# Two one-hot tables gathered in the first step and three in the last, in a DLRM tower on one core

## The chip, the core and the metric

One core of a Trainium2 chip runs the whole kernel. The metric is the time of one execution on the device in microseconds (us), the median over several runs. TensorE (PE) multiplies, VectorE (DVE) and ScalarE (ACT) work elementwise, GpSimd (POOL) issues the indirect DMAs, SyncE (SP) issues the ordinary ones.

## The reference

Each of 2048 samples has a dense vector of 128 numbers and 26 ids, one for each of 26 tables with rows of 128. The 27 vectors of a sample are multiplied pair by pair, and the 351 products, with the dense vector, go through three layers. All in float32.

```python
e = jnp.stack([tbl_0[ids[:, 0]], ..., tbl_25[ids[:, 25]]], axis=1)      # 2048 x 26 x 128
all_emb = jnp.concatenate([bottom[:, None, :], e], axis=1)              # 2048 x 27 x 128
gram = jnp.einsum('bfd,bgd->bfg', all_emb, all_emb)
z = gram[:, triu_i, triu_j]                                             # 351 pairs
h = jnp.concatenate([z, bottom], axis=1)
h = jnp.maximum(h @ W_top1 + b_top1, 0.0)                               # 479 -> 512
h = jnp.maximum(h @ W_top2 + b_top2, 0.0)                               # 512 -> 256
y = h @ W_top3                                                          # 256 -> 1
```

Nine of the tables are small: five with 1250 rows, four with 1000 (features 0, 20, 21 and 25). The other 17 have 1000 to 125000 rows.

## The kernel before

The batch goes in 16 tiles of 128 samples, two tiles (slots 0 and 1) to a step, in 8 steps. The order on every engine is written by hand, with a semaphore for each kind of hand-over.

**The 17 gathered tables.** GpSimd issues one indirect DMA for each table and tile (L247): 128 rows of 512 bytes into `emb`, 34 a step. They go in groups of four tables, the last group of one. From step 1 on, the gathers of a group wait until TensorE has transposed that group of the step before (L245). TensorE transposes a group with the identity matrix (`transpose_group`, L276) into a bank of PSUM, and ScalarE copies it into `embT` (`copy_out`, L380).

**The nine one-hot tables.** They are loaded once into SBUF, in blocks of 125 rows, in four staging buffers, so that the fifth load waits for the first buffer and so on (L200 to L203). ScalarE rounds each table to a shorter format (`round_table`, L402) and VectorE subtracts what it rounded to (`split_lo`, L477); both parts stay. For each step and table, VectorE compares the 256 ids of the step with the row numbers (`make_onehot`, L464), and TensorE multiplies both parts of each block with the one-hot (`read_table`, L266): 2 x 10 matmuls of 256 columns for a table of 1250 rows, 2 x 8 for one of 1000. The result is both tiles' vectors, transposed already. In step 0, the preparation of the tables lies between the one-hots: VectorE makes the one-hot and then the low part for each table in turn (L504 to L506), and ScalarE rounds table m + 2 after it has copied out table m (L404 to L408). There are two buffers for one-hots, so the one-hot of table m waits for the read of table m - 2. SP reloads the 256 ids of a table, spread over all partitions (128 KB), once the one-hot of the step before is made.

**One step on TensorE.** Results pass through a ring of three banks (`RING`, L44 to L46), each bank written once its last content has been copied out: read 0, the pairs' transposes of the tile before, read 1, the h1 products of the tile before, read 2; five times a group of slot 0 and a read (3 to 7); read 8 (feature 25); groups 0 and 1 of slot 1; gram of slot 0; group 2; h2 products of the tile before; pairs' transposes; group 3; first two h1 products of slot 0 (`h1_begin`); group 4 (one transpose); the last two (`h1_end`); gram of slot 1; h2 products. A gram is 128 small products of 27 x 27, a sample each (L287). It waits until the copies of its tile's features are done. The steps are a loop on TensorE, with `If(step != 0)` around what belongs to the tile before; the other engines' programs are written out. The first table read waits for the low parts of two tables: its wait at L260 is for `max(m + 1, 2)`.

## Time and profile before

| | |
|---|---|
| median of 3 runs | 391.09 us (387.84 to 393.04) |
| the profiled execution | 391.81 us, of which the span from first to last instruction 390.0 us |
| mean granted TensorE clock in it | 0.981 of full speed |
| TensorE matmuls busy | 345.9 us (89% of the span) |
| TensorE weight loads busy | 324.1 us (83%) |
| VectorE busy | 228.7 us (59%) |
| ScalarE busy | 149.1 us (38%) |
| GpSimd busy | 263.1 us (67%) |
| moved by DMA | 35.68 MB, mean 91 GB/s |

Busy time of an engine is not time in which it bounds the kernel: matmuls overlap one another, and what matters at each place is which wait ends last. A row of the groups of instructions gives their number, busy time, mean ns of one, and the idle time ahead of them with what ended it. A row of a time line gives start and duration in us, engine, line, operation, output and inputs, how many were merged (x4), and in brackets the idle time just before. Starts count from the first instruction.

### The profile page before, as it was taken

To read this page: it belongs to the slowest core of one execution; us is meant where nothing else is said; L and a number is where in the kernel's file an instruction comes from. 1 tells how busy PE (TensorE), PEld (TensorE's weight loads), DVE (VectorE), ACT (ScalarE), POOL (GpSimd) and SP (SyncE) were. 2 spreads that over 40 slices of the span, in tenths; PEclk is the share of its full clock that TensorE was granted. 3 is DMA by queue.
4 is the path that set the end of the run, shared out by engine and by line. 5 is a ranking of instruction groups with operands and counts; after the bars stand their busy time and mean duration, and the time that the engine had idled before them with its cause. 6 is when DMAs were issued, how large, how long until landed. Compare 5 with 4: busy or idle time off the path is not lost.

```text
span 390.0 us, 14155 instructions
## 1 busy us (share of the span) xinstructions
PE 345.9 (89%) x6369; PEld 324.1 (83%) x6369; DVE 228.7 (59%) x150; ACT 149.1 (38%) x291; POOL 263.1 (67%) x278
## 2 busy tenths in 40 slices
PE   0368648799999999999999999999999999999996
PEld 0368637699789997899889997899889997899885
DVE  4589723168545694359645694359546694359321
ACT  2155424034342444235342444234342444234442
POOL 5777877777777777777777777777777677760000
PEclk9999976899999999999999999999999999999999
DMA  7999952223421342223431333223321342220000
GB/s 171 232 221 233 265 150 69 61 71 98 104 74 50 92 106 76 74 61 106 103 74 54 92 104 73 75 67 102 100 75 54 88 105 56 61 61 0 0 0 3
DMA packets 24550, 35.68 MB, mean 91 GB/s; under 512 B 6404, under 2 KB 18580, under 8 KB 24536
## 3 DMA queue, kind: packets, MB, share of 16 engines
q0 software_dynamic: 8704, 17.84, 18.8%
q1 hardware_dynamic: 15832, 17.67, 18.0%
q8 instruction: 7, 0.11, 0.1%
q14 instruction: 7, 0.06, 0.0%
HBM read 35.48 MB, written 0.01 MB: 91 GB/s over the span
## 4 chain that ended last, share of the span: by engine, by line
PE 76%; DVE 10%; issue 7%; ACT 4%; DMA 2%; SPq 0%; DVEq 0%
PE ring L266 35%; PE gram_ps L287 14%; PE mlp_ps L303 11%; DVE onehot L464 6%; PE ring L276 5%; PE mlp_ps L329 5%; PE mlp_ps L299 4%; PE ring L295 2%; DVE gramT L486 2%; DVE table_lo L477 2%; DMA staged<-tbl 2%; ACT embT L380 2%; ACT pairs L388 1%; ACT gramT L385 1%; ACT embT L397 0%
## 5 line engine op out<-in xcount | busy, mean ns | idle before, releaser
L247 POOL DMA_INDIRECT emb<-tbl,ids_sb x272 | 262.4, 965 | 85.8 <-issue 76.8
L464 DVE TENSOR_TENSOR onehot<-oh_ids_sb,row_ids_ps 125x2560 fp32r<-125x2560 int32 (+1 forms) x72 | 185.1, 2581 | 51.0 <-PE ring L266 42.3
L266 PE MATMUL ring<-onehot,table_hi 125*128 125x256 f32 x656 | 169.0, 296 | 25.1 <-DVE table_lo L477 22.9
L266 PE MATMUL ring<-onehot,table_lo 125*128 125x256 f32 x656 | 161.7, 285 | 0.0
L266 PEld LDWEIGHTS ring<-onehot,table_hi 125*128 125x128 f32 x656 | 126.7, 193 | 29.9 <-issue 23.0
L380 ACT COPY embT<-ring 128x256 f32<-128x256 f32 (+2 forms) x152 | 93.9, 676 | 148.0 <-PE ring L266 117.5
L266 PEld LDWEIGHTS ring<-onehot,table_lo 125*128 125x128 f32 x656 | 127.1, 194 | 0.2
L486 DVE STREAM_TRANSPOSE gramT<-gram_ps 128x864 f32<-128x864 f32 x16 | 17.3, 1082 | 89.2 <-PE gram_ps L287 89.2
L287 PE MATMUL gram_ps<-embT 128*27 128x27 f32 x4096 | 52.7, 195 | 11.7 <-issue 6.7
L287 PEld LDWEIGHTS gram_ps<-embT 128*27 128x27 f32 x4096 | 44.5, 105 | 21.0 <-issue 18.9
L303 PE MATMUL mlp_ps<-pairsT,w1z_sb 117*128 117x128 f32 x384 | 51.3, 277 | 0.1
L303 PEld LDWEIGHTS mlp_ps<-pairsT,w1z_sb 117*128 117x128 f32 x384 | 47.3, 194 | 0.3 <-ACT pairsT L380 0.3
L276 PE MATMUL ring<-ident,emb 128*128 128x128 f32 x272 | 42.9, 278 | 0.1
L393 ACT ACTIVATE h_sb<-mlp_ps,b_sb 128x128 f32<-128x128 f32 x64 | 23.5, 367 | 29.1 <-PE mlp_ps L303 29.1
L276 PEld LDWEIGHTS ring<-ident,emb 128*128 128x128 f32 x272 | 32.2, 144 | 0.3
L329 PE MATMUL mlp_ps<-w_sb,h_sb 128*128 128x256 f32 x128 | 31.9, 393 | 0.0
L329 PEld LDWEIGHTS mlp_ps<-w_sb,h_sb 128*128 128x128 f32 x128 | 23.7, 195 | 2.9
L299 PE MATMUL mlp_ps<-botT,w1b_sb 128*128 128x128 f32 x128 | 23.0, 283 | 0.0
L385 ACT COPY gramT<-gramT 128x169 f32<-128x169 f32 x16 | 5.5, 345 | 41.0 <-DVE gramT L486 40.6
L299 PEld LDWEIGHTS mlp_ps<-botT,w1b_sb 128*128 128x128 f32 x128 | 18.6, 195 | 0.0
L491 DVE TENSOR_TENSOR h_sb<-mlp_ps,b_sb 128x256 f32<-128x256 f32 x16 | 6.8, 424 | 15.8 <-PE mlp_ps L329 15.8
L402 ACT CAST table_hi<-staged 125x1280 fp32r<-125x1280 f32 (+1 forms) x9 | 10.7, 1189 | 9.3 <-DMA staged<-tbl 9.3
(23 smaller groups left out, 64.2 us busy)
## 6 DMA issues: line engine op xcount, KB each, us to landing
oh_ids_sb<-oh_ids SPq DMA_DIRECT2D x72, 128.0 KB, 3.1
emb<-tbl,ids_sb POOLq DMA_INDIRECT x272
staged<-tbl SPq DMA_DIRECT2D x5, 560.0 KB
staged<-tbl SPq DMA_DIRECT2D x4, 448.0 KB
botT<-bottom SPq DMA_DIRECT2D x16, 64.0 KB, 2.1
w1z_sb<-w_pairs SPq DMA_DIRECT2D x1, 702.0 KB
w_sb<-w SPq DMA_DIRECT2D x1, 512.0 KB
staged<-tbl SPq DMA_DIRECT2D x5, 65.0 KB
```

The lines of the kernel that those rows point to most:

```text
L247: pool.indirect_dma_start(out=emb[:, slot, row, :], out_offset=None, in_=tables[row], in_offset=bass.IndirectOffsetOnAxis(ap=ids_sb[:, ste ...
L266: last = pe.matmul(out, part[:, OH_AT[m] + b, :], onehot[m % 2][:, b, :], start=(b == 0 and part is table_hi), stop=(b == n - 1 and part i ...
L276: last = pe.transpose(ring[bank_of(entry)][:, i, :], emb[:, slot, row, :], ident[:, :])
L287: last = pe.matmul(gram_ps[s * QUAD:s * QUAD + N_FEAT, q, 0:N_FEAT], e, e, start=True, stop=True)
L299: pe.matmul(mlp_ps[n % 2][:, 0:P], w1b_sb[:, n * P:(n + 1) * P], botT[:, slot, :], start=True, stop=False)
L303: last = pe.matmul(mlp_ps[n % 2][:, 0:P], w1z_sb[:, k, n * P:(n + 1) * P], pairsT[:, k, :], start=False, stop=(k == KT - 1))
L329: last = pe.matmul(mlp_ps[0][:, 0:H2], h1_sb[:, k, :], w2_sb[:, k, :], start=(k == 0), stop=(k == NT1 - 1))
L380: nc.scalar.copy(out, src).then_inc(s_free, 1)
L393: nc.scalar.activation(h1_sb[:, n, :], mlp_ps[n % 2][:, 0:P], ACT.Relu, bias=b1_sb[:, n:n + 1]).then_inc(s_h1, 1)
L402: nc.scalar.copy(table_hi[:, OH_AT[m]:OH_AT[m] + n, :], staged[m % STAGES][:, 0:n, :]).then_inc(s_hi, 1)
L464: made_it = nc.vector.tensor_tensor(out=onehot[m % 2][:, 0:n, :], in0=oh_ids_sb[0:ROWS_PER_BLOCK, m, :].unsqueeze(1).to_broadcast([ROWS_PE ...
L486: nc.vector.transpose(gramT[:, 0:N_FEAT, 0:QUAD], gram_ps[:, :, 0:N_FEAT].rearrange("p q g -> p g q")).then_inc(s_gT, 1)
```

## The change

In step 0 the one-hot tables 7 and 8 (features 21 and 25), and in step 7 the tables 6, 7 and 8 (20, 21 and 25), are gathered by GpSimd instead of read. Each gathered table needs two indirect DMAs (a tile each) into a new buffer `late_emb`, and two transposes on TensorE instead of 16 matmuls; ScalarE's copy out of the bank is as before. The gathers of step 0 stand between those of slot 0 and slot 1; those of step 7 are issued at the ends of steps 1, 2 and 3, a table each. One-hots and id loads of those tables and steps are left out; the tables are still loaded and split in step 0, as steps 1 to 6 read them. TensorE chooses between read and transposes with conditions inside its loop, for tables 6, 7 and 8. The count of `s_oh` gets one more per step: the first table adds two, so that the first read waits for the low part of table 0 alone. The third h1 product of slot 0 goes ahead of the transposes of slot 1's group 4, and ScalarE's third relu ahead of that group's copy.

```diff
@@ -21,7 +21,9 @@
 BLOCK_KINDS = sorted(set(OH_BLOCKS))
 STAGES = 4
 GATHERED = [f for f in range(N_TABLES) if f not in ONE_HOT]
-LAST_GATHERED = 0
+
+FIRST_LATE, LAST_LATE = 2, 3
+LAST_GATHERED = max(FIRST_LATE, LAST_LATE)
 SLOTS = [-1] + GATHERED + OH
 N_ROWS = 1 + len(GATHERED)
 GROUP = 4
@@ -53,6 +55,11 @@
     return [(f - 1, f) for f in range(1 + j * GROUP, min(1 + (j + 1) * GROUP, N_ROWS))]
 
 
+def late_tables(step):
+
+    return range(NOH - {0: FIRST_LATE, STEPS - 1: LAST_LATE}.get(step, 0), NOH)
+
+
 def bank_of(entry):
     return RING.index(entry) % BANKS
 
@@ -105,7 +112,7 @@
             return ctx.enter_context(nc.semaphore(name))
 
         NG = len(GATHERED)
-        ids_sb = sb("ids_sb", [P, TILES, NG], mybir.dt.uint32)
+        ids_sb = sb("ids_sb", [P, TILES, NG + LAST_GATHERED], mybir.dt.uint32)
         botT = sb("botT", [D, PAIR, P])
         emb = sb("emb", [P, PAIR, NG, D])
         embT = sb("embT", [D, PAIR, P, FPAD])
@@ -125,6 +132,7 @@
         ident = sb("ident", [P, P])
         oh_ids_sb = sb("oh_ids_sb", [P, NOH, MB], mybir.dt.int32)
         row_ids_sb = sb("row_ids_sb", [ROWS_PER_BLOCK, len(BLOCK_KINDS), MAX_BLOCKS])
+        late_emb = sb("late_emb", [P, LAST_GATHERED, PAIR, D])
         staged = [sb(f"staged{i}", [ROWS_PER_BLOCK, MAX_BLOCKS, D]) for i in range(STAGES)]
         table_hi = sb("table_hi", [ROWS_PER_BLOCK, sum(OH_BLOCKS), D], fp32r)
         table_lo = sb("table_lo", [ROWS_PER_BLOCK, sum(OH_BLOCKS), D], fp32r)
@@ -146,6 +154,7 @@
         s_id0 = sem("ident_zeroed")
         s_ident = sem("ident_ready")
         s_emb = [[sem(f"gathered_{s}_{j}") for j in range(GROUPS)] for s in range(PAIR)]
+        s_late = {m: sem(f"late_gathered_{m}") for m in range(NOH - LAST_GATHERED, NOH)}
         s_hi = sem("table_hi_ready")
         s_oh = sem("onehot_ready")
         s_fill = sem("ring_filled")
@@ -166,9 +175,11 @@
         def made(step, m):
 
 
+
+
             if step == 0 or m > 1:
-                return NOH * step + m + 1
-            return NOH * step + 2 - m
+                return (NOH + 1) * step + m + 2
+            return (NOH + 1) * step + (3 if m == 0 else 1)
 
         block = ctx.enter_context(nc.Block())
 
@@ -182,8 +193,9 @@
                 sp.dma_start(oh_ids_sb[:, m, :], oh_ids[step:step + 1, m, :].to_broadcast([P, MB])).then_inc(s_oh_ids[m], 16)
 
             def reload_oh_ids(step, m):
-                if step < STEPS:
-                    sp.wait_ge(s_oh, made(step - 1, m))
+                if step < STEPS and m not in late_tables(step):
+                    if m not in late_tables(step - 1):
+                        sp.wait_ge(s_oh, made(step - 1, m))
                     load_oh_ids(step, m)
 
             def load_table(m):
@@ -196,10 +208,11 @@
             sp.dma_start(ids_sb[:, :, :], ids).then_inc(s_ids, 16)
             sp.dma_start(row_ids_sb[:, :, :], row_ids).then_inc(s_const, 16)
             for m in range(NOH):
-                load_oh_ids(0, m)
+                if m not in late_tables(0):
+                    load_oh_ids(0, m)
                 if m >= STAGES:
                     sp.wait_ge(s_hi, m - STAGES + 1)
-                    sp.wait_ge(s_oh, m - STAGES + 1)
+                    sp.wait_ge(s_oh, made(0, m - STAGES))
                 load_table(m)
                 if m == 2:
                     for slot in range(PAIR):
@@ -237,6 +250,14 @@
             pool.wait_ge(s_id0, 1)
             pool.affine_select(out=ident[:, :], in_=ident[:, :], compare_op=ALU.not_equal, fill=1.0,
                                base=0, pattern=[[-1, P]], channel_multiplier=1).then_inc(s_ident, 1)
+            def gather_late(step, m):
+                for slot in range(PAIR):
+                    row = len(GATHERED) + m - (NOH - LAST_GATHERED)
+                    pool.indirect_dma_start(
+                        out=late_emb[:, m - (NOH - LAST_GATHERED), slot, :], out_offset=None, in_=tables[row],
+                        in_offset=bass.IndirectOffsetOnAxis(ap=ids_sb[:, step * PAIR + slot, row:row + 1], axis=0),
+                    ).then_inc(s_late[m], 16)
+
             pool.wait_ge(s_ids, 16)
             for step in range(STEPS):
                 for slot in range(PAIR):
@@ -248,6 +269,15 @@
                                 out=emb[:, slot, row, :], out_offset=None, in_=tables[row],
                                 in_offset=bass.IndirectOffsetOnAxis(ap=ids_sb[:, step * PAIR + slot, row:row + 1], axis=0),
                             ).then_inc(s_emb[slot][j], 16)
+                    if step == 0 and slot == 0:
+                        for m in late_tables(0):
+                            gather_late(0, m)
+                late = late_tables(STEPS - 1)
+                if 0 < step <= len(late):
+                    if step == 1:
+
+                        pool.wait_ge(s_fill, filled(0, ("A", NOH - 1)))
+                    gather_late(STEPS - 1, late[step - 1])
 
         @block.tensor
         def _(pe):
@@ -257,7 +287,7 @@
             def read_table(step, m):
 
                 entry = ("A", m)
-                pe.wait_ge(s_oh, NOH * step + max(m + 1, 2))
+                pe.wait_ge(s_oh, (NOH + 1) * step + m + 2)
                 wait_bank(step, entry)
                 out = ring[bank_of(entry)][:, 0:PAIR, :].rearrange("p s b -> p (s b)")
                 n = OH_BLOCKS[m]
@@ -267,6 +297,30 @@
                                          start=(b == 0 and part is table_hi), stop=(b == n - 1 and part is table_lo))
                 last.then_inc(s_fill, 1)
 
+            def transpose_late(step, m, count):
+                entry = ("A", m)
+                pe.wait_ge(s_late[m], count)
+                wait_bank(step, entry)
+                for slot in range(PAIR):
+                    last = pe.transpose(ring[bank_of(entry)][:, slot, :], late_emb[:, m - (NOH - LAST_GATHERED), slot, :], ident[:, :])
+                last.then_inc(s_fill, 1)
+
+            def table_or_late(step, m):
+
+                in_first, in_last = m in late_tables(0), m in late_tables(STEPS - 1)
+                with ExitStack() as conditions:
+                    if in_first:
+                        conditions.enter_context(pe.If(step != 0))
+                    if in_last:
+                        conditions.enter_context(pe.If(step != STEPS - 1))
+                    read_table(step, m)
+                if in_first:
+                    with pe.If(step == 0):
+                        transpose_late(step, m, 16 * PAIR)
+                if in_last:
+                    with pe.If(step == STEPS - 1):
+                        transpose_late(step, m, 16 * PAIR * (2 if in_first else 1))
+
             def transpose_group(step, slot, j):
                 entry = ("T", slot, j)
                 rows = group_features(j)
@@ -313,11 +367,14 @@
                 h1_pairs(0)
                 h1_pairs(1)
 
+            def h1_next(step, slot, n):
+                pe.wait_ge(s_h1, H1_FROM + NT1 * (step * PAIR + slot) + n - 1)
+                h1_bottom(step, slot, n)
+                h1_pairs(n)
+
             def h1_end(step, slot):
                 for n in range(2, NT1):
-                    pe.wait_ge(s_h1, H1_FROM + NT1 * (step * PAIR + slot) + n - 1)
-                    h1_bottom(step, slot, n)
-                    h1_pairs(n)
+                    h1_next(step, slot, n)
 
             def h2_products(step, slot):
                 t = step * PAIR + slot
@@ -341,8 +398,8 @@
                 read_table(step, 2)
                 for j in range(GROUPS):
                     transpose_group(step, 0, j)
-                    read_table(step, 3 + j)
-                read_table(step, 8)
+                    table_or_late(step, 3 + j)
+                table_or_late(step, 8)
                 transpose_group(step, 1, 0)
                 transpose_group(step, 1, 1)
                 gram(step, 0)
@@ -353,8 +410,9 @@
                 transpose_pairs(step, 0)
                 transpose_group(step, 1, 3)
                 h1_begin(step, 0)
+                h1_next(step, 0, 2)
                 transpose_group(step, 1, 4)
-                h1_end(step, 0)
+                h1_next(step, 0, 3)
                 gram(step, 1)
                 h2_products(step, 0)
             transpose_pairs(STEPS - 1, 1)
@@ -436,8 +494,8 @@
                     act.wait_ge(s_w, 16 * 6)
                 h1_relu(step, 0, 0)
                 h1_relu(step, 0, 1)
+                h1_relu(step, 0, 2)
                 copy_out(step, ("T", 1, 4))
-                h1_relu(step, 0, 2)
                 h1_relu(step, 0, 3)
 
             round_table(0)
@@ -455,7 +513,7 @@
         def _(dve):
             def make_onehot(step, m):
                 n = OH_BLOCKS[m]
-                dve.wait_ge(s_oh_ids[m], 16 * (step + 1))
+                dve.wait_ge(s_oh_ids[m], 16 * (step + (0 if m in late_tables(0) else 1)))
                 if m >= 2:
                     dve.wait_ge(s_fill, filled(step, ("A", m - 2)))
                 elif step > 0:
@@ -467,7 +525,7 @@
                     in1=rows.unsqueeze(2).to_broadcast([ROWS_PER_BLOCK, n, MB]),
                     op=ALU.is_equal)
                 if step > 0:
-                    made_it.then_inc(s_oh, 1)
+                    made_it.then_inc(s_oh, 2 if m == 0 else 1)
 
             def split_lo(m):
 
@@ -475,7 +533,7 @@
                 dve.wait_ge(s_tab[m % STAGES], 32 * (m // STAGES + 1))
                 dve.wait_ge(s_hi, m + 1)
                 nc.vector.tensor_tensor(out=table_lo[:, OH_AT[m]:OH_AT[m] + n, :], in0=staged[m % STAGES][:, 0:n, :],
-                                        in1=table_hi[:, OH_AT[m]:OH_AT[m] + n, :].bitcast(fp32), op=ALU.subtract).then_inc(s_oh, 1)
+                                        in1=table_hi[:, OH_AT[m]:OH_AT[m] + n, :].bitcast(fp32), op=ALU.subtract).then_inc(s_oh, 2 if m == 0 else 1)
 
             def transpose_gram(step, slot):
                 t = step * PAIR + slot
@@ -502,12 +560,13 @@
             nc.vector.tensor_copy(row_ids_ps[0:ROWS_PER_BLOCK, :, 0:MAX_BLOCKS], row_ids_sb[:, :, :]).then_inc(s_const_ps, 1)
             dve.wait_ge(s_const_ps, 1)
             for m in range(NOH):
-                make_onehot(0, m)
+                if m not in late_tables(0):
+                    make_onehot(0, m)
                 split_lo(m)
             dve.wait_ge(s_w, 16 * 6)
             for step in range(STEPS):
                 if step > 0:
-                    for m in range(2, NOH):
+                    for m in range(2, late_tables(step).start):
                         make_onehot(step, m)
                 if step + 1 < STEPS:
                     make_onehot(step + 1, 1)
```

## Rows read from the trace of the kernel before

**Rows 1.** Groups by line: count, busy us, mean ns; idle before, releasers

```profile
L247 POOL DMA_INDIRECT emb<-tbl,ids_sb x272 | 262.4, 965 | 85.8 <-issue 76.8 <-PE ring L276 4.8 <-DMA ids_sb<-ids 1.8
L266 PE MATMUL ring<-onehot,table_hi 125*128 125x256 f32 x656 | 169.0, 296 | 25.1 <-DVE table_lo L477 22.9 <-DVE onehot L464 1.6 <-ACT embT L380 0.2
```

**Rows 2.** Time line of TensorE, steps 1, 4 and 7: grams and slot 1's group 3

```profile
103.56 3.81 PE L287 MATMUL gram_ps<-embT 128*27 128x27 f32 x256
...
242.20 0.60 PE L276 MATMUL ring<-ident,emb 128*128 128x128 f32 x4
...
366.62 2.33 PE L287 MATMUL gram_ps<-embT 128*27 128x27 f32 x256
...
371.68 0.60 PE L276 MATMUL ring<-ident,emb 128*128 128x128 f32 x4
...
375.89 2.34 PE L287 MATMUL gram_ps<-embT 128*27 128x27 f32 x256
```

**Rows 3.** Time line of GpSimd: gathers 1, 28, 29 and 272 of 272

```profile
3.22 1.10 POOL L247 DMA_INDIRECT emb<-tbl,ids_sb  x1 [1.75 <-DMA ids_sb<-ids]
...
40.86 0.94 POOL L247 DMA_INDIRECT emb<-tbl,ids_sb  x1 [0.30 <-issue]
42.11 1.78 POOL L247 DMA_INDIRECT emb<-tbl,ids_sb  x1 [0.30 <-issue]
...
348.74 0.94 POOL L247 DMA_INDIRECT emb<-tbl,ids_sb  x1 [0.30 <-issue]
```

**Rows 4.** Stretch 26 to 40 us: busy us (count), granted clock, DMA share, GB/s

```profile
26.00:40.00 14.00, 10.97 (x87) 10.04 (x86) 14.00 (x9) 7.82 (x11) 11.26 (x10) 1.00 1.05 232
```

**Rows 5.** Time line of step 0: subtracts, first read, third one-hot, last rounding

```profile
10.10 1.49 DVE L477 TENSOR_TENSOR table_lo<-staged,table_hi 125x1280 fp32r<-125x1280 f32 x1 [0.97 <-ACT table_hi L402]
...
15.86 0.58 PE L266 MATMUL ring<-onehot,table_hi 125*128 125x256 f32 x1 [15.86 <-DVE table_lo L477]
...
20.59 2.82 DVE L464 TENSOR_TENSOR onehot<-oh_ids_sb,row_ids_ps 125x2560 fp32r<-125x2560 int32 x1 [4.87 <-PE ring L266]
...
41.86 1.21 DVE L477 TENSOR_TENSOR table_lo<-staged,table_hi 125x1024 fp32r<-125x1024 f32 x1
...
42.96 1.05 ACT L402 CAST table_hi<-staged 125x1024 fp32r<-125x1024 f32 x1 [0.25 <-DMA staged<-tbl]
```

**Rows 6.** Tile botT (16 loads of 64 KB): issue to landing

```profile
DMA to landing us min/median/max: 1.9/2.1/10.7
```

**Rows 7.** Time line of TensorE: the first gram, with slot 1's groups ahead

```profile
48.54 1.04 PE L276 MATMUL ring<-ident,emb 128*128 128x128 f32 x8
49.61 1.61 PE L287 MATMUL gram_ps<-embT 128*27 128x27 f32 x108
53.22 2.00 PE L287 MATMUL gram_ps<-embT 128*27 128x27 f32 x128 [1.99 <-issue]
58.05 0.49 PE L287 MATMUL gram_ps<-embT 128*27 128x27 f32 x20 [2.83 <-issue]
```

**Rows 8.** Time line of ScalarE, step 7: the third relu of slot 0

```profile
375.10 0.37 ACT L393 ACTIVATE h_sb<-mlp_ps,b_sb 128x128 f32<-128x128 f32 x1 [0.35 <-PE mlp_ps L303]
```

**Rows 9.** Chain of waits in step 7, group 3 to the gram: start, us, what

```profile
358.67 0.44 PE ring L276 x4
...
361.14 2.28 DVE onehot L464
...
363.54 2.18 PE ring L266 x16
```

**Rows 10.** Chain of waits where step 4 begins

```profile
164.49 2.39 PE ring L266 x20
166.88 0.33 PE ring L295 x3
167.21 2.40 PE ring L266 x20
```

**Rows 11.** Waits by pair: us in total, times, longest

```profile
PEld ring L266 <- issue: 23.0, 16, 15.9
```

## The prediction

> **What bounds the kernel now.** I read the page's groups first, then the chain of waits, then the time line of each engine at the start and in the last step, because the diff touches only step 0, step 7 and what GpSimd issues in steps 1 to 3. The costliest group of TensorE is the table read, 656 matmuls for the high halves of the tables [rows 1] and as many for the low ones; they start 0.12 us apart (one 8-block read is 16 of them, 1.9 us). In the middle steps the chain of waits is TensorE back to back, a step every 43.8 us ((366.62 - 103.56) / 6, the first grams of steps 7 and 1 [rows 2]). GpSimd is the second engine to look at: 272 gathers of 0.94 us with 0.30 us of issue between them, and nearly all of its idle time is that issue [rows 1]. From the first gather at 3.22 to the last at 348.74 it hardly pauses [rows 3]. One gather each 1.25 us, 34 a step, is 42.5 us against the 43.8 us of a step: it is almost a second bound. Step 0 is different: DMA share 1.05 from 26 to 40 us [rows 4], VectorE preparing tables, TensorE waiting.
>
> **The first read.** Now it starts at 15.86, released by the second table's subtract [rows 5]. The first subtract ends at 10.10 + 1.49 = 11.59 [rows 5]; with its count of two the read may start at 11.7, 4.1 us earlier. The one-hot of table 2, which waits for that read and starts at 20.59 [rows 5], moves to 16.5, and with it each later pair of one-hot and subtract, as far as the tables are there. The tables are the doubt: ScalarE's rounding of the ninth waited for its DMA until 42.96 [rows 5], and the DMA engines were full. Asking earlier doesn't bring them earlier; only the two id loads that go (256 KB, at 232 GB/s 1.1 us [rows 4]) do. So the ninth table lands at about 41.8. ScalarE is in order, its round of that table (1.05) stands ahead of three copies (0.4 + 0.4 + 0.7), so feature 25 is copied out at 44.4, where the gram that waits for it starts at 49.61 now [rows 7]. Up to there 5 us are possible.
>
> **What is late next: the gathers of step 0.** Four gathers are put between slot 0's 17 and slot 1's 17. The transpose of slot 1's group 1 stands ahead of the first gram and needs the first 25 gathers now and 29 after the change. The 29th starts at 42.11 and takes 1.78, to 43.89 [rows 3]. Landing isn't shown for a gather; a 64 KB load lands 2.1 us after its issue [rows 6]. Lower end 0, upper end 10 us (10.7 is the longest landing of those same loads [rows 6], behind others in the full queue); I take 2.1, since gathers have their own queue and 1.25 us between them. So 46.0, four transposes, first gram at 46.2 against 49.61: **3.4 us gained**, less than the 5 above. The slow gathers of 1.78 are those that meet a subtract of VectorE (the one at 41.86 for the gather at 42.11 [rows 3, 5]); the number of subtracts stays nine, so I keep that delay (4.8 us by the 29th).
> The Trainium skill (SBUF — State Buffer, Who interferes with whom) says that a tensor_tensor with two SBUF inputs contends with GpSimd's reads, but it infers that descriptor writing is not held. By that inference the 29th gather would be in at 41.2 and the gain would be the 5 us of ScalarE's chain; the trace has 1.78 beside 0.94 and decides.
>
> The first gram pauses for 1.99 and 2.83 us with nothing awaited [rows 7], once, in step 0 alone: code that arrives for the first time. I leave both; so nothing more is gained in step 0. What each is worth is a rival below. The matmuls that go in step 0 (32, 3.8 us) lie under these waits and are not counted again.
>
> **Steps 1 to 6.** The same work; the loads of ids, the one-hots and waits of step 1 stay behind their old cover. Is GpSimd in time? Without any pause the p-th gather starts at 7.6 + 1.25 p (from 3.22, 1.249 apart, plus 5.6 us of stalls in step 0), and is usable 3.0 later. The closest place is group 3 of slot 1 in step 4: the number is 38 + 3 x 34 + 6 + 34 - 1 = 179 of the new order, 234.2, against 242.20 in the kernel before [rows 2]. So TensorE may run 8.0 us ahead there before it waits; it is 3.4 ahead. Cost 0 while that cover stands.
>
> **The moved h1 product and ScalarE copy.** Twice nothing: TensorE executes the third h1 product before the single transpose instead of after. ScalarE's copy of that transpose now stands behind relu 2, which runs at 375.10 [rows 8], so the copy ends near 375.8, just when the gram wants to start (375.89 [rows 2]). Bounds: 0, or the 0.4 us of that copy each step (3 us in all). I take 0.05 a step: **-0.4**.
>
> **The last step.** From the transpose of group 3 at 358.67 the chain runs through a read, a one-hot of 2.28 us that is waited for, another read and a copy, to the gram at 366.62 [rows 9]: 7.9 us. After: 48 matmuls (5.8 us) become six transposes (0.11 us apart), and the bound turns to ScalarE, which starts copies 0.42 us (2 features) or 0.58 us (4 features) apart and lets three banks go round. From 358.67: transposes done 359.1, copies of group 3, feature 20, group 4, features 21, 25 start at 359.1, 359.7, 360.1, 360.5 and 361.0 with each bank's turn, the last ends 361.65. Gram at 361.8: **4.8 us gained**. Bounds 4 (each copy waits a full hand-over) to 6 (only matmul time counts).
>
> **What GpSimd takes back.** A gram takes 3.81 us while gathers are issued and 2.33 in the last step of the kernel before, where none are left [rows 2]; the chain shows it resting once per 1.25 us. After, GpSimd issues 10 more gathers, 12.5 us less what it used to wait (about 2.7 us): the last starts at 7.6 + 1.25 x 282 = 359.8. The gram of slot 0 in step 7 begins at 361.8 - 3.4 = 358.4 and has gathers beside it until 360.7: **-0.8 us**. Its group 3 of slot 1 (gather 281) is usable at 361.6, wanted at 371.68 - 7.4 = 364.3 [rows 2]: no wait.
>
> **Sum.** 3.4 + 4.8 - 0.8 - 0.4 = 7.0 us off. The profiled execution took 391.81 (span 390.0), so 384.8; it was 0.7 above the median of 391.09, by which it is 384.1. I say 384.4.
>
> **Rivals.**
> *GpSimd becomes the bound.* If the first gram's pauses vanish with the new layout of the code, or the gathers land at once, TensorE runs ahead until it waits for gather 281 in step 7. For it: one gather each 1.25 us, and only 2.7 us of slack in eight steps. Group 3 of slot 1 then runs at 361.6 instead of 371.68, 10.1 us earlier, and nothing can be earlier: span 379.9, time 381 to 381.7. Against it: the pauses stand in code that has to be fetched in any case.
> *The start gives nothing.* The full DMA queues are the bound of step 0 to its end: the tables, the ids for step 1 and the code come when they did, and gathers land late (the upper end above). Then only step 7 counts: 4.8 - 1.2 = 3.6, time 387.5 to 388.2. For it: share 1.05 [rows 4]. Against it: what TensorE waits for in step 0 is VectorE's subtract, 22.9 us [rows 1], not DMA.
> *Slower: the conditions around the reads.* `table_or_late` puts ten conditional jumps into each step of TensorE's program, 80 in all, five skipped over in each middle step. Price from rows: from the read to the pairs' transposes and on, over two existing conditions, no time passes: 164.49 + 2.39 = 166.88, + 0.33 = 167.21 [rows 10]. The other bound: besides the first, 15 unexplained gaps before reads sum to 23.0 - 15.9 = 7.1 us [rows 11]; over the 32 existing jumps that is 0.22 each, for 80 17.8 us and a time of 402. It outweighs the gain from 0.09 us per jump, and is slower by 2% from 0.19. I take 0, since the rows that touch a jump show none, and reads 7 and 8 stand before a wait anyway.
> The Trainium skill (Advanced Engine Details and Errata, Control Flow Timing) gives a compare-and-branch about 0.108 us; 80 of them exposed would be 8.6 us by that page, an estimate, and the time 393. The trace's existing jumps don't agree, as they are hidden.
>
> **How the numbers follow.** Forecast (382.5 to 386) 0.44; GpSimd bound (380.5 to 382.5) 0.22; start gives nothing (386 to 389.5) 0.22; jumps 0.12, half of it within 2% and half slower than that. Two per cent, about what a measurement can tell here, is 7.8 us, so faster means under 383.3: the second case and half of the forecast's, 0.44. Slower by over 2%: 0.05. The rest 0.51. The range 380.5 to 389.0 leaves out the jumps and the tail.
>
> **What would show it.** First read at 11.7; first gram near 46.2, its releaser a gather or the transposes of slot 1; the first gram of step 1 at 100.2 instead of 103.56; steps 1 to 6 at 43.8 us; first gram of step 7 at 358.4; last gather near 359.8 without waits. Wrong: a step over 44 us (jumps), TensorE waiting ahead of L276 in steps 1 to 7 (GpSimd bound), a first gram at 48 or later (start gives nothing), or one without pauses.

## The result, and the profile after

Beside the kernel before, the changed kernel took 385.7 us (median of 20 runs, 384.32 to 388.07) against 389.2 us (20 runs, 386.28 to 393.04): 0.9% less by the medians. The ratio, which takes the runs near the fastest of each kernel, is 0.9943 (0.9921 to 0.9965). It is faster, by less than the 2% line. On another chip, beside 11 runs of the kernel before, it was 385.88 against 390.74, ratio 0.9877 (0.9833 to 0.9921). The forecast was 384.4 us and 1.7% less than 391.1.

The profiled execution has a span of 383.8 us against 390.0. The groups by line on its page, which answer to [rows 1]:

```profile
span 383.8 us, 14091 instructions
L268 POOL DMA_INDIRECT emb<-tbl,ids_sb x272 | 262.2, 964 | 84.4 <-issue 76.8
L296 PE MATMUL ring<-onehot,table_hi 125*128 125x256 f32 x616 | 159.3, 297 | 18.4 <-DVE table_lo L535 16.7
```

40 matmuls of each half are gone, and TensorE waits 16.7 us for subtracts instead of 22.9. The waits by pair (us in total, times, longest) hold something that the kernel before did not have:

```profile
PE ring L296 <- DVE table_lo L535: 16.7, 5, 12.5
PE ring L330 <- DMA emb<-tbl,ids_sb: 7.4, 2, 4.4
PE ring L305 <- DMA late_emb<-tbl,ids_sb: 2.5, 1, 2.5
```

Three waits for gathers. The time line of TensorE shows where they stand:

```profile
12.47 0.57 PE L296 MATMUL ring<-onehot,table_hi 125*128 125x256 f32 x1 [12.47 <-DVE table_lo L535]
...
41.47 0.43 PE L305 MATMUL ring<-ident,late_emb 128*128 128x128 f32 x2 [2.47 <-DMA late_emb<-tbl,ids_sb]
46.35 1.11 PE L330 MATMUL ring<-ident,emb 128*128 128x128 f32 x4 [4.45 <-DMA emb<-tbl,ids_sb]
50.47 1.11 PE L330 MATMUL ring<-ident,emb 128*128 128x128 f32 x4 [3.00 <-DMA emb<-tbl,ids_sb]
51.51 3.48 PE L341 MATMUL gram_ps<-embT 128*27 128x27 f32 x218
56.80 0.68 PE L341 MATMUL gram_ps<-embT 128*27 128x27 f32 x38 [1.81 <-issue]
```

The first read starts 3.4 us earlier than in [rows 5], and yet the first gram starts 1.9 us **later** than in [rows 7]. Its end, 57.5, is still 1.1 us earlier than before (58.5), because it has one pause of 1.8 us instead of two of 4.8 in sum. The chain of waits names what set its start (start, us, what):

```profile
44.73 5.61 DMA emb<-tbl,ids_sb
...
50.47 1.11 PE ring L330 x4
```

The 29th gather is issued at 44.73 and has landed at 50.34. Over the whole kernel gathers land after

```profile
DMA to landing us min/median/max: 2.4/2.5/9.3
```

(the tile `emb`, where a wait shows the landing). The 29th took 5.6, beside full DMA queues. TensorE's long wait costs clock too. Windows, with the last three columns granted clock, DMA share and GB/s:

```profile
40.00:44.00 4.00, 0.43 (x2) 0.20 (x2) 1.22 (x1) 2.67 (x5) 3.09 (x4) 0.78 1.04 271
44.00:48.00 4.00, 1.11 (x4) 0.71 (x4) 0.00 (x0) 0.50 (x1) 3.08 (x4) 0.50 1.00 320
48.00:52.00 4.00, 1.53 (x45) 1.21 (x49) 2.82 (x1) 0.59 (x2) 3.00 (x4) 0.50 0.47 142
64.00:68.00 4.00, 4.00 (x63) 3.88 (x63) 0.00 (x0) 1.60 (x5) 3.08 (x4) 0.74 0.25 70
```

TensorE was busy 0.43 us in the stretch in which the clock fell to the lower level (a granted clock of 0.5, 1.2 of 2.4 GHz). It came back between 64 and 68 us, in work that has no gap from 60.24 on. The kernel before falls there too, 12 us later, in the pauses of its gram.

The last step (time line of TensorE, then of GpSimd):

```profile
355.60 0.60 PE L330 MATMUL ring<-ident,emb 128*128 128x128 f32 x4
...
357.35 0.43 PE L305 MATMUL ring<-ident,late_emb 128*128 128x128 f32 x2 [0.54 <-ACT embT L438]
358.28 0.43 PE L305 MATMUL ring<-ident,late_emb 128*128 128x128 f32 x2 [0.50 <-issue]
...
359.63 3.10 PE L341 MATMUL gram_ps<-embT 128*27 128x27 f32 x256
...
365.45 0.60 PE L330 MATMUL ring<-ident,emb 128*128 128x128 f32 x4
...
369.72 2.34 PE L341 MATMUL gram_ps<-embT 128*27 128x27 f32 x256
```

```profile
360.82 0.94 POOL L268 DMA_INDIRECT emb<-tbl,ids_sb  x1 [0.30 <-issue]
```

The kernel before has the transposes of group 3 of slot 1 here:

```profile
358.50 0.60 PE L276 MATMUL ring<-ident,emb 128*128 128x128 f32 x4
```

From these transposes to the gram it is 355.60 to 359.63, 4.0 us, against 8.1 (358.50 to 366.62 [rows 2]) before: 4.1 gained. The gram takes 3.10 instead of 2.33, as gathers still run beside it: 0.8 given back.

### The profile page after: what moved, and what is told of

The parts are those of the page before. It is cut to its first block, busy times and chain, and to the rows that moved or that the text cites. A ratio compares the mean times of both kernels' runs of the same rounds, so it can differ in the third digit from the quotient of the medians.

```text
span 383.8 us, 14091 instructions
## 1 busy us (share of the span) xinstructions
PE 339.8 (89%) x6299; PEld 317.8 (83%) x6299; DVE 217.8 (57%) x145; ACT 149.4 (39%) x291; POOL 273.5 (71%) x288
## 4 chain that ended last, share of the span: by engine, by line
PE 74%; POOL 9%; DVE 6%; issue 5%; ACT 3%; DMA 2%; DVEq 0%
PE ring L296 31%; PE gram_ps L341 14%; PE mlp_ps L357 12%; POOL emb L268 7%; PE mlp_ps L386 6%; PE ring L330 6%; DVE onehot L522 5%; PE mlp_ps L353 4%; PE ring L349 2%; ACT embT L438 2%; DMA emb<-tbl,ids_sb 1%; POOL late_emb L256 1%; DVE gramT L544 1%; ACT pairs L446 1%; DMA ids_sb<-ids 1%
## 5 line engine op out<-in xcount | busy, mean ns | idle before, releaser
L522 DVE TENSOR_TENSOR onehot<-oh_ids_sb,row_ids_ps 125x2560 fp32r<-125x2560 int32 (+1 forms) x67 | 174.0, 2604 | 48.0 <-PE ring L296 37.5
L296 PE MATMUL ring<-onehot,table_hi 125*128 125x256 f32 x616 | 159.3, 297 | 18.4 <-DVE table_lo L535 16.7
L296 PE MATMUL ring<-onehot,table_lo 125*128 125x256 f32 x616 | 152.6, 286 | 0.0
L296 PEld LDWEIGHTS ring<-onehot,table_hi 125*128 125x128 f32 x616 | 119.6, 194 | 22.4 <-issue 16.5
L296 PEld LDWEIGHTS ring<-onehot,table_lo 125*128 125x128 f32 x616 | 119.9, 195 | 0.2
L341 PE MATMUL gram_ps<-embT 128*27 128x27 f32 x4096 | 52.6, 196 | 8.1 <-issue 3.4
L357 PE MATMUL mlp_ps<-pairsT,w1z_sb 117*128 117x128 f32 x384 | 52.3, 280 | 0.1
L330 PE MATMUL ring<-ident,emb 128*128 128x128 f32 x272 | 44.0, 283 | 7.7 <-DMA emb<-tbl,ids_sb 7.4
L357 PEld LDWEIGHTS mlp_ps<-pairsT,w1z_sb 117*128 117x128 f32 x384 | 48.3, 197 | 0.3 <-ACT pairsT L438 0.3
L386 PE MATMUL mlp_ps<-w_sb,h_sb 128*128 128x256 f32 x128 | 30.8, 383 | 0.2
L386 PEld LDWEIGHTS mlp_ps<-w_sb,h_sb 128*128 128x128 f32 x128 | 23.2, 190 | 2.7
```

Of the source, the lines that this page charges most:

```text
L296: last = pe.matmul(out, part[:, OH_AT[m] + b, :], onehot[m % 2][:, b, :], start=(b == 0 and part is table_hi), stop=(b == n - 1 and part i ...
L330: last = pe.transpose(ring[bank_of(entry)][:, i, :], emb[:, slot, row, :], ident[:, :])
L341: last = pe.matmul(gram_ps[s * QUAD:s * QUAD + N_FEAT, q, 0:N_FEAT], e, e, start=True, stop=True)
L357: last = pe.matmul(mlp_ps[n % 2][:, 0:P], w1z_sb[:, k, n * P:(n + 1) * P], pairsT[:, k, :], start=False, stop=(k == KT - 1))
L386: last = pe.matmul(mlp_ps[0][:, 0:H2], h1_sb[:, k, :], w2_sb[:, k, :], start=(k == 0), stop=(k == NT1 - 1))
L522: made_it = nc.vector.tensor_tensor(out=onehot[m % 2][:, 0:n, :], in0=oh_ids_sb[0:ROWS_PER_BLOCK, m, :].unsqueeze(1).to_broadcast([ROWS_PE ...
```

## The experiments

Two theories at first. **A**: step 0 is held by its gathers, which land late in the full queues; the four new ones push back the 29th, which the first gram needs. **B**: the pauses of the first gram are fixed, and what was lost lies in them and the clock. **C** came from the first four runs: the queues hold back the *code* of the first gram as well, so that its end moves much less than its start. Times are medians. The runs come in three sets, each on one chip with its own runs of the kernel before: the first set has the first two headings (391.08 us for the kernel before), the second the next three (390.16), the third the last (390.74). Two equal kernels came out at 390.8 and 391.08 by medians, but at a ratio of 1.0083 (1.0040 to 1.0126), where 1.000 within 0.003 was expected, as 29 runs reach lower than 12. So I go by medians and traces where the difference is under 1%. Each trace is of one execution: the end of the first gram is at 58.5 us in one trace of the kernel before and at 56.0 in the other.

### The kernel before, again

No edit. 

> The kernel before, once more, for a second trace of its start and for what two equal kernels differ by. Theory A (step 0 of the changed kernel is held by its gathers landing late): ratio 1.000 within 0.003, first gram again near 49.6 us, and the span follows from how many of the pauses (2 to 3 us) the first gram has: with one pause less than the 390.0 us trace, about 387. Theory B (the first gram's pauses are fixed): two pauses again and a span of 390 us.

390.8 us, span 388.8. The first gram starts at the same time and pauses twice again, but its pauses are shorter (time line of TensorE):

```profile
49.83 1.56 PE L287 MATMUL gram_ps<-embT 128*27 128x27 f32 x108
51.78 1.90 PE L287 MATMUL gram_ps<-embT 128*27 128x27 f32 x128 [0.39 <-issue]
55.52 0.49 PE L287 MATMUL gram_ps<-embT 128*27 128x27 f32 x20 [1.83 <-issue]
```

and the window from 48 to 50 us (last columns clock, DMA share, GB/s):

```profile
48.00:50.00 2.00, 1.95 (x39) 1.74 (x41) 2.00 (x1) 1.07 (x3) 1.61 (x2) 1.00 0.65 160
```

Here the queues were draining by 49 us (share 0.65 from 48 to 50, where the first trace has 0.99, and 0.80 from 50 to 52), and the first pause ends 1.4 us earlier, at 51.78 instead of 53.22. B's fixed pauses are out.

### Only the last step, only the first step, neither

```diff
-FIRST_LATE, LAST_LATE = 2, 3
+FIRST_LATE, LAST_LATE = 0, 3    # in turn 2, 0 and 0, 0
```

In the run without any gather, the buffer `late_emb`, which nothing uses there, is left out too.

> Tables gathered in the last step alone (three); step 0 reads all nine, first read early. Theory A: only 25 gathers stand ahead of the first gram, the last of them issued at 37 us and landed by 43; the reads bound it, gram at 46.5 us instead of 51.5 with the full change. Time about 4 to 5 us below the changed kernel's, ratio to before 0.980 to 0.985. Theory B (the gathers of step 0 cost nothing, what was lost lies in pauses and clock): the same time as the full change or more, since 32 matmuls come back, ratio 0.994 to 1.000.

> Tables gathered in the first step alone (two), all nine read in the last. Theory A: first gram at 51.5 us as with the full change, so nothing won there, and the 4.1 - 0.8 us of the last step go: ratio 1.000 to 1.005. Theory B: half of the change's gain, 0.996 to 0.998.

> No table is gathered; only the early first read and the moved h1 product are left. Theory A: first gram at 46.5 us, 3 us earlier than before, and all of it kept: ratio 0.991 to 0.994, as good as the whole change. Theory B: the early read is worth nothing as the DMA queues are full, gram at 49 us, ratio 0.998 to 1.002.

Only the last step: 384.46 us, ratio 0.9848 (0.9796 to 0.9900). Only the first: 389.01, 0.9963 (0.9925 to 1.0001). Neither: 389.79 (383.2 to 392.12), 0.9881 (0.9821 to 0.9941). The first grams, of the first and the third:

```profile
46.15 1.35 PE L341 MATMUL gram_ps<-embT 128*27 128x27 f32 x97
49.71 2.08 PE L341 MATMUL gram_ps<-embT 128*27 128x27 f32 x128 [2.22 <-issue]
54.27 0.59 PE L341 MATMUL gram_ps<-embT 128*27 128x27 f32 x31 [2.48 <-issue]
```

```profile
46.32 1.61 PE L341 MATMUL gram_ps<-embT 128*27 128x27 f32 x108
52.67 2.04 PE L341 MATMUL gram_ps<-embT 128*27 128x27 f32 x128 [4.74 <-issue]
56.40 0.49 PE L341 MATMUL gram_ps<-embT 128*27 128x27 f32 x20 [1.70 <-issue]
```

Theory A's starts are met within 0.4 us: 46.2 and 46.3 without the four gathers, 51.1 with them. But its times are not, by the medians: the first kernel is 1.2 us below the full change (385.7, in another set) and not 4 to 5, the second 2.1 below the kernel before and not level, the third 1.3 below and not 2.3 to 3.5. By the ratios the first would fit A, and the third, whose interval takes in A's 0.991 to 0.994, but the second B. So the times alone decide little. Where the gram starts 5 us earlier, it pauses longer, and ends at 54.9 and 56.9, where the traces with the four gathers have 56.2 (only the first step), 57.5 and, below, 56.1. That is C.

The profile shows the code itself, in a queue of its own on the same 16 DMA engines. Read in windows of 0.2 us, every pause in a first gram, in all fourteen traces, ends 2.2 to 3.0 us after a packet of 16 KB of that queue starts. And the packet is later where the queues are full. These rows are from the kernel before again (52.8 to 53.0) and from the last step alone with the weights held back, below (52.6 to 52.8):

```profile
q8 instruction: 1, 0.02, 41.6%
```

```profile
q8 instruction: 1, 0.02, 35.9%
```

The piece before the pause had begun at 51.78 in the first, so its packet came 1.0 us later, at a share of 0.35; in the second it had begun at 49.59, 3.0 us before the packet, at 0.93 to 1.05. What sets off a fetch, the profile doesn't show.

### Weights held back

```diff
+            for m in (1, 0):
+                reload_oh_ids(1, m)
+            sp.wait_ge(s_emb[1][1], 64)
             sp.dma_start(w1z_sb[:, :, :], ...
...
-            for m in (1, 0):
-                reload_oh_ids(1, m)
```

> The full change, with the six weight loads (1.6 MB) held back until the gathers of slot 1's group 1 have landed, and the first two id loads of step 1 put ahead of them. Theory A (gathers land 5.6 us after their issue because the DMA queues are full): the last gather ahead of the first gram lands 2 to 3 us after its issue, the first gram starts near 48 instead of 51.5. Theory C (what bounds step 0 is the bytes in the queues up to 50 us: gathers and the code of the first gram come when they have drained): the queues drain twice, the gram starts earlier but pauses again while the weights move, its end stays within 1 us of 57.5, and the time within 1 us of the full change. By A alone the time falls by 3 us.

> Tables gathered in the last step alone, with the weight loads held back in the same way. First gram at 45 to 46 us, as the nine reads set it. Theory C: the gathers it waits for land by 42 us, the weights move from 42 to 49 and the gram's first pause ends at 50 to 52, so nothing is gained over the kernel with the last step alone (384.5 us median). Theory A alone: no pause depends on the queues, also nothing gained; only if the code came ahead of the weights would it be 2 us faster.

The full change with it: 388.66 us. The queues are nearly empty from 40 to 48 us (share 0.14 and 0.19), and the landing is short now again:

```profile
45.20 2.49 DMA emb<-tbl,ids_sb
```

```profile
48.85 3.56 PE L342 MATMUL gram_ps<-embT 128*27 128x27 f32 x218
56.61 0.68 PE L342 MATMUL gram_ps<-embT 128*27 128x27 f32 x38 [4.20 <-issue]
```

```profile
44.00:48.00 4.00, 0.19 (x1) 0.20 (x2) 0.00 (x0) 0.00 (x0) 3.09 (x4) 0.50 0.19 51
54.00:56.00 2.00, 0.00 (x0) 0.00 (x0) 0.00 (x0) 0.00 (x0) 1.70 (x2) 0.50 1.01 215
```

The first fence is the chain of waits, the second TensorE's time line, the third two windows. So 3.1 us of the 5.61 are the queues' (2.49 is left), and the other delay is GpSimd's: its 29th gather is issued at 45.20 even here, not at 42.11. The code pause, 1.81 us in the full change, is 4.20 while the weights move. The gram ends at 57.3, as C said, but the time is not within 1 us of the full change, as it said too: it is 3 us *worse*, since VectorE waits for the last weight until 57.55 (the chain), ahead of its one-hot and of the transposition of the gram, and TensorE's pairs wait 4.20 us for that. With the last step alone it is 384.79 us, nothing gained, as both theories said. The first pause ends at 49.59, a little before C's 50 to 52: it lasts only 1.95 us although the share is 1.03, as its packet had started at 46.8. The second lasts 3.83 us while the weights move.

### The early read taken out of the full change

```diff
-                pe.wait_ge(s_oh, (NOH + 1) * step + m + 2)
+                pe.wait_ge(s_oh, (NOH + 1) * step + max(m + 2, 3))
```

> The full change without its early first read: the first read waits for two tables again and starts at 16 us. Theory A: the first gram is held by its gathers at 51.5 us either way, so the early read is worth nothing within the full change: same time within 1 us. The rival (the early read carries the gain of step 0): the first gram moves to 53 or later and the time rises by 3 us.

385.2 us, where the full change took 385.7 and 385.9 in other sets. The first read starts 4.3 us later, and nothing follows from it:

```profile
16.74 0.57 PE L296 MATMUL ring<-onehot,table_hi 125*128 125x256 f32 x1 [16.74 <-DVE table_lo L535]
...
49.64 1.11 PE L330 MATMUL ring<-ident,emb 128*128 128x128 f32 x4 [4.77 <-DMA emb<-tbl,ids_sb]
50.68 3.55 PE L341 MATMUL gram_ps<-embT 128*27 128x27 f32 x219
```

### More in the queues

The kernel with the last step alone, with two weights loaded twice.

```diff
+            sp.dma_start(w1z_sb[:, :, :], ...).then_inc(s_twice, 16)
+            sp.dma_start(w2_sb[:, :, :], ...).then_inc(s_twice, 16)
+            sp.wait_ge(s_twice, 32)
             sp.dma_start(w1z_sb[:, :, :], ...
```

> Tables gathered in the last step alone, and two of the weights (1.2 MB) are loaded twice, the first time ahead of the six loads, so that the DMA queues are full some 5 us longer. Theory C: the first gram still starts near 46 us, but its first pause ends 2 to 3 us after the queues have drained, at 55 to 57 instead of 49.7, and the ids for the one-hot that stands ahead of the transpose of the gram come as late; time 5 us over the kernel with the last step alone. If the pause doesn't depend on the queues, it ends at 50 and the gram ends at 55.

387.25 us (383.66 to 389.81), 2.8 over the kernel without it (384.46, in another set), rather than 5. The wait let the queues drain between the two sets, so the first code block came in time and the second met the second wave (TensorE's time line, then windows with clock, DMA share and GB/s at the end):

```profile
45.87 3.46 PE L345 MATMUL gram_ps<-embT 128*27 128x27 f32 x225
54.42 0.59 PE L345 MATMUL gram_ps<-embT 128*27 128x27 f32 x31 [5.09 <-issue]
```

```profile
44.00:46.00 2.00, 2.00 (x34) 1.75 (x36) 0.00 (x0) 1.00 (x3) 1.68 (x2) 1.00 0.30 83
48.00:50.00 2.00, 1.16 (x88) 0.86 (x77) 0.00 (x0) 0.00 (x0) 1.43 (x2) 1.00 1.00 354
54.00:56.00 2.00, 1.58 (x35) 1.18 (x34) 0.16 (x1) 0.00 (x0) 1.68 (x2) 0.50 1.05 307
```

The gram ends at 55.0, where the rival of C had it: that term of the expectation fails. But a pause of 5.09 us beside full queues, where the same block took 2.48 and 1.88 us at shares of 0.49 and 0.32, is C's mark, moved from the first block to the second: its packet starts at 51.8, about 4.4 us after the piece before it began (an estimate, as no pause marks that start).

### All on one chip

> The changed kernel once more, on the chip of the three beside it, for a direct comparison. Median 385.5 us, first gram at 51 us with one pause of 1 to 2 us, last step 4 us shorter and 0.8 us of that given back in its gram.

> Tables gathered in the last step alone, again, beside the full change. If the two tables of the first step are worth nothing (gathers 5.6 us late against two short reads): the same median as the full change or up to 1.5 us below. If they carry a gain of their own, 1 us or more above.

> One table gathered in the first step instead of two. Theory A: 27 gathers ahead of the first gram instead of 29, so it starts 2.5 us earlier, near 49. Theory C: its code then pauses as much longer, the end of the gram stays near 56 and the time within 1 us of the full change. By A alone 2.5 us less.

> Tables gathered in the last step alone, and the first read waiting for two tables as before: what is left is the last step and the moved h1 product. First gram near 50. Theory C (the end of the first gram is set by the queues and its code, wherever it starts): less than 1.5 us above the kernel with the early read. Theory A alone: the full 3.5 us of the early start lost.

The last is the edit of the early read above, with `FIRST_LATE = 0`; the third has `FIRST_LATE = 1`.

| kernel | us | ratio to before | first gram from, to | first gram of step 1 |
|---|---|---|---|---|
| full change | 385.88 | 0.9877 (0.9833 to 0.9921) | 50.6, 56.1 | 99.9 |
| last step alone | 383.36 | 0.9820 (0.9774 to 0.9867) | 47.5, 55.8 | 99.4 |
| one table in the first step | 384.41 | 0.9830 (0.9783 to 0.9876) | 49.6, 55.4 | 99.5 |
| last step alone, late read | 386.13 | 0.9854 (0.9800 to 0.9908) | 50.1, 56.6 | 102.7 |

Beside the kernel with the last step alone, the two tables of the first step cost 2.5 us (383.36 to 385.88; no run of the first above 385.04, one of six of the second below that), more than the 1.5 that was expected at most. With one table the ranges overlap (383.0 to 385.64); its time lies between what C and A said. Without the tables of the last step the medians go the other way, 389.01 with the two tables and 389.79 without, in wide ranges.

Where these 2.5 us lie, the traces show, and it isn't the start: the first gram of step 1 is at 99.9 and 99.4, and the full change is 0.7 us ahead at the first gram of step 6 (318.65 against 319.39). It is the last step, first of the full change, then of the last step alone:

```profile
358.27 3.64 PE L341 MATMUL gram_ps<-embT 128*27 128x27 f32 x256
```

```profile
354.90 0.60 PE L330 MATMUL ring<-ident,emb 128*128 128x128 f32 x4
...
358.23 2.33 PE L341 MATMUL gram_ps<-embT 128*27 128x27 f32 x256
```

The four gathers of step 0 push all later ones back, so that the last starts at 360.64 instead of 356.62, beside the gram: 1.3 us. And from group 3 to the gram it is 3.3 us without the tables of the first step (so in all five traces of that kind) and 4.1 with them (354.17 to 358.27), where 0.47 us of issue stands ahead of the last transposes: 0.8 us. Together 2.1, less the 0.7 that it was ahead, 1.3 of the two spans (383.0 and 381.7). The rest of the 2.5 lies between executions.

The early read is worth 2.8 us by the medians without the two tables (386.13, 382.47 to 386.92, against 383.36) and nothing with them (385.2 and 385.7 to 385.9). C's "under 1.5 us" was too small; A's 3.5 is nearer. The ends of the two first grams differ by 0.8 us, as C has it, but the first grams of step 1 by 3.3. In that gap the clock is lower for longer: the eight h2 products (L386) take 3.64 us with the late read and 1.99 with the early one, and the stretch from 72 to 74 us has a granted clock of 0.50 against 1.00. So neither theory has all of it.

The kernel with the last step alone has the lowest median of all that ran, in both of its sets: 6.6 and 7.4 us under the kernel before.

## Why the prediction was wrong

Point by point, by its own steps.

**The first read** (4.1 us earlier): right within 0.8 us, 12.47 against 11.7. ScalarE had its chain done at 42.6 where 44.4 was forecast.

**The gathers of step 0** (29th at 42.11, 46.0 usable, 3.4 us gained): this is the step that failed. It was the right wait, named ahead, with two terms too small. The issue came at 44.73 and not at 42.11: 2.6 us, as nine gathers ahead of it were slowed by subtracts, by 6.4 us in sum, where it had been seven by 3.8 (the section on the hardware has the rule). That the nine subtracts stay nine was no reason to keep the delay: in the kernel before the eighth slowed the 29th itself and the ninth came later, and the phases differ. From issue to landing it was 5.61, not 3.9: 1.7 us. With 0.1 us of hand-over and the transposes, which took 1.0 us at the low clock where 0.2 was allowed, the gram starts at 51.51 instead of 46.2. The bound of 10.7 us that was named for a landing behind others would have been the better guide.

**The first gram's pauses** ("I leave both"): wrong, in the other direction. They are the time until code arrives, as was said, but that depends on the queues. In the full change one packet of code came at 43.4 us, while TensorE stood waiting for gathers, so that only one pause was left. Each trace has its own: 4.8 us in the first of the kernel before, 2.2 in the second, 1.8 and 1.6 in the two of the full change, 6.4 in the one without any gather. So part of the late start came back: 1.9 us later at the start of the gram, 1.1 earlier at its end, 2.1 earlier at the first gram of step 1 (101.44 against 103.56). Gained at the start: 2.1 us, not 3.4.

**Steps 1 to 6**: right. GpSimd is never late there, and the ten jumps cost nothing that shows (43.7 us a step from the first gram of step 1 to that of step 6, before 43.9): the fourth step begins 2.9 us earlier than in [rows 10], the seventh at 336.57 against 339.47, again 2.9.

```profile
161.62 2.38 PE ring L296 x20
...
336.57 2.38 PE ring L296 x20
```

In the last step 0.50 us of issue stands ahead of the last table's transposes, in the four traces of kernels that gather tables 7 and 8 in both steps (0.47 to 0.50) and in none with the last step alone. It may be the second condition around these tables; no run shows that apart.

**The last step** (4.8): 4.1, and 4.8 where the first step gathers nothing (8.1 less 3.3): the price was right for these tables alone, and what was left out is what the first step's tables do to it. **What GpSimd takes back** (0.8): 0.8, with the last gather at 360.8 (359.8 forecast), and 1.3 in the other trace. It is the price of the first step's four gathers: with the last step alone the gram takes 2.33 and nothing is taken back. **The moved h1 product** (0.05 a step): from group 3 to the second gram 4.27 us (369.72 - 365.45) against 4.21 in [rows 2]; no run undid it alone.

**Sum and base.** In the two profiled executions 6.2 us went (390.0 to 383.8), against 7.0: 2.9 by step 4, 4.1, less 0.8. But the first trace of the kernel before was a late one of its spread: its queues were still at a share of 0.80 from 50 to 52 us and its pauses were 4.8 us, and the median of three runs, 391.1, stood 1.9 above that of twenty, 389.2. The medians give 3.5 us and the ratio of 0.9943 asks for 2.2, the forecast gave 7: the mechanism of the last step holds, and what was over-sized is the gain at the start, by the gathers' landing and by a base taken from a trace with long pauses. The range, 380.5 to 389.0, holds the time. Of the rivals, "the start gives nothing" came nearest, with 3.6 us off against 3.5 by the medians. That is partly luck: the trace has 2.1 us gained by the first gram of step 1. What it said of the gathers, that they land late behind full queues, is what happened.

**Not settled.** No run changed the order of the gathers in step 0, or moved the subtracts off them. What the clock's fall in step 0 costs was not measured apart from the waits that go with it, nor what the second condition costs in the last step.

## What to carry to other kernels

A transfer's cost is not its issue alone: where the queues are full, ask when the last one lands that the next stage needs, and count every transfer put ahead of it. A read that lies under a wait is free to keep, and replacing it with a gather on the queue which ends that wait makes the wait longer. Where the engine that issues the gathers has hardly any slack, as here, every gather added at the start moves the last one back, into work at the end that was free of them. And take the base of a sum from more than one trace when the start has pauses that differ from run to run.

## What the runs showed of the hardware

**Gathers land in 2.5 us, or in 5.6.** 64 KB by an indirect DMA: 2.49 us from issue to landing with a DMA share of 0.19, 5.61 with a share of 1.00 for its first 3 us. In the four other traces where TensorE waits for such a gather in step 0 beside full queues, it was 4.75 to 6.52.

**Code comes through the same DMA engines.** The grams of step 0 pause, and those of later steps don't by more than 0.1 us. The pieces between two pauses are exactly 128 matmuls of the trace, 256 instructions with their weight loads (a product of 27 x 27 is two such matmuls). Pauses in the first gram that began in a window of 2 us with a share under 0.8 lasted 0.4 to 2.8 us, those that began at 0.8 or more 2.0 to 5.1. In the full change six of the seven packets of the instruction queue q8 move in the first 74 us and one after 200; the loop's code isn't fetched anew in each step. The Trainium skill (Runtime: NRT & Kernel Launch, Instruction fetch mechanics) says that the sequencer fetches blocks of 256 instructions by its own DMA queue, in order, and that the cost is mostly hidden. The block size and the queue agree with the trace; the cost doesn't, where small matmuls run through a block in 1.9 us.

**A subtract holds a gather until it ends.** In the changed kernel's time line, VectorE's subtract and the gather issued just after it:

```profile
10.84 1.49 DVE L535 TENSOR_TENSOR table_lo<-staged,table_hi 125x1280 fp32r<-125x1280 f32 x1 [1.51 <-ACT table_hi L460]
```

```profile
10.96 2.19 POOL L268 DMA_INDIRECT emb<-tbl,ids_sb  x1 [0.30 <-issue]
```

The subtract ends at 12.33 and the gather at 13.15, 0.82 later. The same 0.82 stands in [rows 3, 5]: the subtract ends at 43.07, the gather at 43.89. A gather alone takes 0.94, so one that is issued at a subtract's start takes longest. One issued just before a subtract isn't held (14.71, 0.94 us, beside the subtract of 14.98), and each of the nine subtracts holds the next gather. So the number of subtracts met and their phase both count. The Trainium skill (SBUF — State Buffer, Who interferes with whom) has both halves, that two SBUF inputs hold a GpSimd instruction that reads SBUF, and, as inferred, that descriptor writing is not held; the gathers here are held, nine times of nine.
